# The third of three squares in a Newton step moves from ScalarE to GpSimd

### What does this kernel compute?

```python
s = jnp.einsum('bhnd,bhmd->bhnm', Q, K) * scale
s_masked = jnp.where(mask, s, -1e+30)
lam = s_masked.max(-1) + 1.0
for _ in range(4):
    d = jnp.maximum(lam[..., None] - s, EPS)
    w = jnp.where(mask, 1 / d, 0.0)
    f = w.sum(-1) - 1.0
    fp = -jnp.where(mask, 1 / d**2, 0.0).sum(-1)
    lam = lam - f / fp
p = jnp.where(mask, 1 / jnp.maximum(lam[..., None] - s, EPS), 0.0)
o = jnp.einsum('bhnm,bhmd->bhnd', p / p.sum(-1, keepdims=True), V)
```

### Which lines change?

The loop of squares on ScalarE covers two banks instead of three. GpSimd gets a body of the same steps as the other engines; in each Newton step it waits for both root instructions of the slot, multiplies the third bank of the roots by itself into the third bank of `w`, and raises a semaphore of its own. VectorE waits for that semaphore ahead of the third bank's statistics, and counts two squares a step from ScalarE instead of three.

```diff
+    w2_ready = each_slot("w2_ready")
@@ block.gpsimd
+            def body(i, first=False, last=False, tail=False):
+                for step in steps(tail):
+                    for s, use, n, u, chunk, phase in active(i, step, first, tail):
+                        if 1 <= phase <= NEWTON:
+                            part = slice(2 * BANK, 3 * BANK)
+                            pool.wait_ge(root_ready[s], (use * (NEWTON + 1) + phase) * 2)
+                            pool.tensor_tensor(w[s][:, part], root[s][:, part], root[s][:, part], ALU.mult)\
+                                .then_inc(w2_ready[s], 1)
+
+            bodies(pool, body)
@@ block.scalar
             def squares(k, s):
-                for bank in range(3):
+                for bank in range(2):
                     part = slice(bank * BANK, (bank + 1) * BANK)
-                    if bank < 2:
-                        act.wait_ge(root_ready[s], k * 2 + 1 + bank)
+                    act.wait_ge(root_ready[s], k * 2 + 1 + bank)
                     act.activation(w[s][:, part], root[s][:, part], ACT.Square).then_inc(w_ready[s], 1)
@@ block.vector, moments
-                    if pos == 0:
-                        dve.wait_ge(w_ready[s], k * 3 + bank + 1)
+                    if pos == 0 and bank < 2:
+                        dve.wait_ge(w_ready[s], k * 2 + bank + 1)
+                    elif pos == 0:
+                        dve.wait_ge(w2_ready[s], k + 1)
```

### What does the profiler show before the change?

The page is one execution under the profiler, slowest core; times in us unless marked ns, Lnnn a source line. Parts: engine busy times, 40 slices in busy tenths (PEclk is TensorE's granted clock), DMA queues, the critical chain, the costliest instruction groups (busy, mean ns, idle before and its releaser), DMA issues. The chain is left out here.

```text
span 5837.1 us, 94104 instructions
## 1 busy us (share of the span) xinstructions
PE 4721.8 (81%) x32404; PEld 3427.3 (59%) x32404; DVE 3057.0 (52%) x9450; ACT 2916.2 (50%) x6727; POOL 363.0 (6%) x491
## 2 busy tenths in 40 slices
PE   6777777777777777772819999999979999997998
PEld 4555555555555555562716666666645555555776
DVE  4666666666666666650035555555534444444444
ACT  4656556565665656640315545555535555554222
POOL 0000000000000000004151111111100000000000
PEclk8888988888998888866959999999989999997999
DMA  0000000000000000101210000000000000000001
GB/s 12 9 9 9 9 5 8 8 8 9 8 8 6 8 8 9 43 1 54 75 40 1 0 0 0 0 0 0 0 5 5 5 4 4 5 5 15 0 0 29
DMA packets 115142, 61.65 MB, mean 11 GB/s; under 512 B 50848, under 2 KB 108960, under 8 KB 114976
## 3 DMA queue, kind: packets, MB, share of 16 engines
q1 hardware_dynamic: 108960, 46.23, 3.1%
q0 software_dynamic: 6016, 13.64, 0.8%
HBM read 26.06 MB, written 18.87 MB: 8 GB/s over the span
## 5 line engine op out<-in xcount | busy, mean ns | idle before, releaser
L564 ACT ACTIVATE s_root<-s_dist 128x512 f32<-128x512 f32 x960 | 743.6, 809 | 947.1 <-PE s_dist L484 944.7
L637 DVE BATCH_NORM_STATS2 s_st<-s_w 128x6 f32<-128x512 f32 (+7 forms) x2048 | 774.8, 446 | 821.3 <-ACT s_w L572 821.3
L484 PE MATMUL s_dist<-s_step_hi,ident_h 128*128 128x512 f16 (+7 forms) x2048 | 368.8, 319 | 597.4 <-DVE s_step_hi L653 597.4
L572 ACT ACTIVATE s_w<-s_root 128x512 f32<-128x512 f32 x1152 | 639.4, 628 | 0.0
L484 PEld LDWEIGHTS s_dist<-s_step_hi,ident_h 128*128 128x128 f16 x2048 | 169.7, 105 | 745.3 <-DVE s_step_hi L653 661.3
L1464 ACT ACTIVATE mla_att<-mla_scores,mla_peak 128x128 f32<-128x128 f32 (+1 forms) x1024 | 340.3, 429 | 476.8 <-DVE mla_peak L1536 476.8
L1474 ACT ACTIVATE gqa_attT<-gqa_scores 128x512 f32<-128x512 f32 x384 | 208.4, 594 | 585.8 <-PE gqa_scores L1427 585.8
L1536 DVE TENSOR_REDUCE mla_peak<-mla_scores 128x4 f32<-128x1024 f32 (+1 forms) x192 | 234.8, 1223 | 492.4 <-PE mla_scores L1417 492.4
L474 PE MATMUL s_dist<-s_kT,s_qM 128*128 128x256 f32 (+7 forms) x2048 | 421.3, 362 | 11.3 <-DMA s_qM<-s_qT 11.3
L1464 ACT ACTIVATE gqa_att<-gqa_scores,gqa_peak 128x128 f32<-128x128 f32 (+1 forms) x1024 | 417.1, 443 | 22.2 <-DVE gqa_peak L1536 22.2
L1759 PE MATMUL mla_scores<-mla_kM,mla_qT 128*128 128x512 f32 x768 | 384.2, 623 | 13.0 <-DMA mla_kM<-mla_kT 13.0
(11 more groups left out here) (242 smaller groups left out, 8168.0 us busy)
## 6 DMA issues: line engine op xcount, KB each, us to landing
s_qM<-s_qT SPq DMA_DIRECT2D x512, 8.0 KB
mla_kM<-mla_kT SPq DMA_DIRECT2D x512, 8.0 KB
slots<-s_slot_zeros SPq DMA_DIRECT2D x8, 640.0 KB, 6.8
s_rows<-slots SPq DMA_DIRECT2D x40, 128.0 KB, 2.1
done<-s_res POOLq DMA_DIRECT2D x40, 128.0 KB, 2.2
s_xin<-in_L_attn_x SPq DMA_DIRECT2D x32, 128.0 KB, 2.3
s_xres<-in_L_attn_x SPq DMA_DIRECT2D x32, 128.0 KB, 2.1
s_w<-in_L_ffn_W SPq DMA_DIRECT2D x16, 256.0 KB, 3.4
```

The lines of the kernel that those rows point to most:

```text
L484: last = pe.matmul(interleaved(dist[s], bank)[:, pos:pos + keys, :], identity[:, :], broadcast_middle(values[:, 2 * group:2 * group + 2], ...
L564: act.activation(root[s][:, part], dist[s][:, part], ACT.Abs_reciprocal_sqrt)\
L572: act.activation(w[s][:, part], root[s][:, part], ACT.Square).then_inc(w_ready[s], 1)
L637: last = dve.bn_stats(st[s][:, 2 * group:2 * group + 2, :].rearrange("p h c -> p (h c)"), w[s][:, at:at + 2 * keys_of(b)])
```

### What were the times without the change?

| | before |
|---|---|
| time, median of 3 | 5831.39 us (5823.41 to 5834.03) |
| the profiled execution's time, its span | 5838.71 us, 5837.1 us |
| busy share of the span: PE, DVE, ACT, POOL | 81%, 52%, 50%, 6% |
| busy in 1000 to 1500 us (first stage): PE, DVE, ACT, POOL | 381.98, 309.64, 300.53, 0.00 us |
| granted TensorE clock in that stretch | 0.89 |
| `bn_stats` of the stage (L637) | 2048, 446 ns each |
| squares of the stage (L572) | 1152, 628 ns each |

### Did it help?

Slower: a run takes 1.0% more time than it did.

With the change the kernel took 5882.68 us (median of 6 runs, 5865.24 to 5904.0) against 5825.18 us of the kernel before on the same chip: a ratio of 1.0101, interval 1.0076 to 1.0126. It is about 57 us slower.

The account below looks back on a forecast made before the run. The prediction took the first attention stage to be bounded by a chain of operations across engines, not a busy engine. The move neither gained nor cost in one-chunk steps and gained little at meetings: 5829 us, range 5812 to 5852.

Parts of the forecast that it names:

- The step with one slot active: First attention stage, one chunk active: third square off the path, GpSimd's bank ready 0.68 us before VectorE wants it.
- The step in which two slots meet: Where two chunks meet: second chunk's roots up to 0.56 us earlier, but VectorE sets the end; a few microseconds at most.
- The way to a slower kernel: GpSimd's square beside statistics takes 2.09 us, 0.37 us late in 384 steps: 142 us, near 5973 us; slower given 0.18.

### Why was the prediction wrong?

**The main cause.** The time was forecast to stay where it was, at 5829 us; it was 5882.68, 1.01% above before. VectorE was held by GpSimd: when VectorE begins an operation that reads two tensors of SBUF while GpSimd squares its bank, that operation ends only when the square does. In the 48 steps in which both slots are in Newton steps (the meetings), GpSimd's 1.04 us square for the second slot falls into the row of small operations with which VectorE makes the first slot's correction. One of them took 0.9 to 1 us instead of 0.17 in 47 of the meetings, 36.5 us in all over their usual time. Holding GpSimd back in the meetings until that row is done, with all 384 squares still on GpSimd, brought the kernel to 5827.77 us, 0.9992 of the kernel before beside it (0.9982 to 1.0002). The Trainium skill says it in "GPSIMD Engine Reference", section "1. Specifications": GpSimd shares its SBUF interfaces with VectorE, with contention for VectorE instructions that have two SBUF inputs or run in a two-port mode. The traces agree for the first kind: beside a square, the held two-operand operations took 0.53 to 1.05 us instead of 0.17, while a reciprocal of one operand kept its 0.22 us and the statistics their 693 ns.

**The step with one slot active: right.** The prediction said that the third square is off the path there, and that GpSimd, with 1.04 us and 0.1 us for the hand-off, would have the bank ready before VectorE wants it. The square took 1.043 us and began 0.08 us behind the roots. With 336 of the 384 squares on GpSimd and only the 48 of the meetings left to ScalarE the kernel took 5824.44 us, 0.9982 of before (0.9972 to 0.9991), no loss at all.

**The step in which two slots meet: this failed.** The prediction saw that VectorE sets the end there, busy with the first slot's step when the second slot's squares are ready, and concluded that little comes of the change there. It asked only when the third bank would be ready. It did not ask what VectorE executes during the 1.04 us of GpSimd's work. In the one-slot step that is the statistics, with one operand; in the meeting it is a chain of operations with two. Since VectorE sets the end there, a hold of up to 0.8 us went into the step: from the first slot's correction before to that of the meeting it took 9.06 us instead of 8.37.

**The way to a slower kernel: the wrong mechanism.** The prediction priced a square that takes twice as long beside the statistics, 142 us in 384 steps. Neither slowed: 1043 ns for the square, 693 ns for the statistics. What slowed was VectorE's small operations, in 47 steps.

**The size: the clock.** The prediction had no term for TensorE's clock. Two kernels that had the collision but left ScalarE all or most of its squares (one let GpSimd square into a tile that nothing reads, the other moved the squares of the meetings alone) lost about 20 us for 27 to 29 us of held time. The changed kernel lost 57 us for 36.5 and, in a second set of runs, 69. In its trace TensorE waited 2.48 us on average for the first slot's correction in a meeting, against 1.72 before, and in the 9 us behind, its mean granted clock was 0.73 instead of 0.97, so part of that time went at 1.2 GHz instead of 2.4. The step behind the meeting grew from 6.49 to 7.06 us, the one after it from 7.06 to 7.38. With the 0.69 us of the meeting itself that is 76 us over 48 meetings. About half of it came back in the first slot's other three steps, which were 0.42, 0.22 and 0.18 us shorter; why they were is not shown. The two profiled executions lie 39 us apart. Six matmuls of zeros in TensorE's wait, with the collision left as it was, brought the clock there to 1.00, the step behind to 6.39 us, and the loss from 1.09% to 0.25%. The Trainium skill's "TensorE: Matmul & The Clock Gate", section "What's actually happening", has the throttled state as the default that activity lifts; that run agrees.

**What stays open.** In the two kernels that lost about 20 us TensorE waited nearly as long in the meeting (2.32 us on average), yet the clock behind fell only to 0.89 or 0.90. The traces tell part of the reason. Meetings come in three kinds in turn, by the chunks that meet. In the third kind TensorE waited 2.66 us in the kernel that only added GpSimd's work and 2.59 us in the changed one, and the clock behind fell alike, to 0.78 and 0.76. In the first two kinds it waited less with the work only added, 1.72 and 2.58 us against 2.02 and 2.83, and there the clock behind was 0.99 and 0.93 against 0.70 and 0.74. So the higher average goes with shorter waits in these two kinds; no run lengthened the wait alone. The matmuls of zeros also lifted the clock of the whole kernel above that of before (0.92 against 0.91), so the 0.84% that they gave back is not all repair of the damage. And no run tried a GpSimd instruction with one operand, so it is not shown whether that would hold VectorE too.

### What carries over to other kernels?

Before a piece of work goes to an idle GpSimd, list what VectorE executes in the same microseconds, in every phase of the schedule, and how many tensors of SBUF each operation reads: beside 1.04 us of GpSimd, a 0.17 us operation became one of up to 1.05 us. Work that is off the path in seven steps of eight may still hold up the path in the eighth; where GpSimd can wait until VectorE is in one-operand work, one semaphore settles it. And a short hold on the path can cost more than its length (57 us for 36.5 here), if TensorE waits behind it and its clock falls.

### What did the runs show of the hardware that was not expected?

The hold lasts to the end of GpSimd's instruction: each of the 47 held operations of the changed kernel ended 25 to 30 ns behind the end of a GpSimd instruction, however small its own work (10 columns), and GpSimd's square was longer by 0.04 us at most (1.08 against 1.04). A two-operand operation that had begun before the square finished in its usual time (at 1019.65 with 0.17 us, the square from 1019.69).
